# The second FFN product in fp32r passes with w2 stationary, on one core

**Trace summary.** The page is one execution under the profiler, slowest core; times in us unless marked ns, Lnnn a source line. Parts: engine busy times, 40 slices in busy tenths (PEclk is TensorE's granted clock), DMA queues, the critical chain, the costliest instruction groups (busy, mean ns, idle before and its releaser), DMA issues.

```text
span 4559.4 us, 84082 instructions
## 1 busy us (share of the span) xinstructions
PE 4349.3 (95%) x27204; PEld 3622.5 (79%) x27204; DVE 2980.2 (65%) x8881; ACT 2273.6 (50%) x4162; POOL 1566.1 (34%) x1541
## 2 busy tenths in 40 slices
PE   3499999999999999999999999999999999999999
PEld 2388888878878887888888788878878888888887
DVE  5866766667666666666667667667667666667531
ACT  3445555445545455555455555445555455555432
POOL 0233233333234332234333234332234332234341
PEclk8699999999999999999999999999999999999999
DMA  4444444344434444444444344444334444344321
GB/s 136 135 154 159 132 133 135 121 158 160 133 118 135 135 158 154 132 131 130 135 158 158 120 133 135 136 159 152 132 124 131 143 158 146 130 134 135 99 93 38
DMA packets 436400, 615.43 MB, mean 135 GB/s; under 512 B 42705, under 2 KB 314771, under 8 KB 435885
## 3 DMA queue, kind: packets, MB, share of 16 engines
q1 hardware_dynamic: 362156, 473.69, 32.9%
q0 software_dynamic: 73728, 135.56, 8.2%
HBM read 339.41 MB, written 337.64 MB: 148 GB/s over the span
## 4 chain that ended last, share of the span: by engine, by line
PE 81%; DVE 9%; ACT 6%; issue 3%; DMA 0%; SPq 0%; DVEq 0%; POOL 0%; ACTq 0%; POOLq 0%
PE psum L595 34%; PE psum L580 28%; PE psum L455 11%; PE psum L544 3%; ACT T L634 3%; PE psum L494 3%; PE psum L593 1%; ACT un L658 1%; DVE above L861 1%; DVE count L866 1%; DVE T L800 1%; DVE xs_lo L909 1%; ACT g L672 1%; DVE y_out L922 1%; ACT xs_hi L665 1%
## 5 line engine op out<-in xcount | busy, mean ns | idle before, releaser
L595 PE MATMUL psum<-w,g 128*128 128x256 f32 x8192 | 1982.9, 382 | 0.0
L595 PEld LDWEIGHTS psum<-w,g 128*128 128x128 f32 x8192 | 1531.0, 190 | 259.7 <-issue 36.2
L672 ACT ACTIVATE g<-psum,fb 128x512 f32<-128x512 f32 x1024 | 704.2, 688 | 1556.8 <-PE psum L580 1556.8
L422 POOL DMA_INDIRECT x_table<-T,index x1024 | 1017.7, 994 | 888.6 <-issue 866.2
L434 POOL DMA_INDIRECT out<-y_out,row_id x512 | 547.2, 1069 | 2101.5 <-DVE y_out L922 1952.7
L580 PE MATMUL psum<-xs_hi,w_hi 128*128 128x512 f32 x2048 | 958.6, 468 | 4.6 <-issue 2.7
L580 PE MATMUL psum<-xs_hi,w_lo 128*128 128x512 f32 x2048 | 811.3, 396 | 0.0
L580 PE MATMUL psum<-xs_lo,w_hi 128*128 128x512 f32 x2048 | 810.5, 396 | 0.0
L782 DVE BATCH_NORM_STATS2 stats<-T 128x6 f32<-128x256 f32 x1024 | 360.5, 413 | 282.9 <-ACT T L625 280.0
L634 ACT ACTIVATE T<-T,offset,rstd 128x256 f32<-128x256 f32 x1024 | 528.1, 592 | 0.0
L825 DVE SCALAR_TENSOR_TENSOR branch<-psum,coef,branch 128x512 f32<-128x512 f32 x512 | 365.2, 748 | 243.6 <-ACT branch L651 243.1
(11 more groups left out here) (117 smaller groups left out, 3532.8 us busy)
## 6 DMA issues: line engine op xcount, KB each, us to landing
T<-x_tokens SPq DMA_DIRECT2D x256, 512.0 KB, 5.5
X<-x SPq DMA_DIRECT2D x256, 512.0 KB, 4.3
out<-T SPq DMA_DIRECT2D x256, 512.0 KB, 3.5
rows<-x_table SPq DMA_DIRECT2D x128, 520.0 KB, 3.5
x_table<-T,index POOLq DMA_INDIRECT x1024
out<-y_out,row_id POOLq DMA_INDIRECT x512, 4.3
T<-ffn_w SPq DMA_DIRECT2D x1, 1024.0 KB, 5.3
w<-ffn_w SPq DMA_DIRECT2D x1, 1024.0 KB, 7.8
```

The costliest lines, as they stand in the source:

```text
L422: pool.indirect_dma_start(x_table[q], IndirectOffsetOnAxis(ap=index[:, j:j + 1], axis=0), T[q][:, j, :], None, bounds_check=CHOSEN - 1, oo ...
L595: m = nc.tensor.matmul(y_ps[half][:, (i % 2) * C:(i % 2 + 1) * C], g[r][:, tokens(i, P)], w2[:, h, :], start=False, stop=(h == HB - 1), sk ...
L672: nc.scalar.activation(g[g_place(p.q, s)][:], bank[:], ACT.Gelu_apprx_tanh, bias=fb1[:, h:h + 1]).then_inc(s_g, 1)
```

**Timings so far.**

| quantity | value |
|---|---|
| median of 3 runs | 4564.66 us (4562.96 to 4564.93) |
| profiled execution, its time | 4561.23 us |
| profiled execution, its span | 4559.4 us |
| TensorE busy | 4349.3 us, 95% |
| VectorE busy | 2980.2 us, 65% |
| ScalarE busy | 2273.6 us, 50% |
| GpSimd busy | 1566.1 us, 34% |
| mean granted TensorE clock | 0.984 |
| chain that ended last | TensorE 81%, VectorE 9%, ScalarE 6%, issue 3% |
| second product (L595) | 8192 records, 1982.9 us |
| first product (L580) | 6144 records, 958.6 + 811.3 + 810.5 us |
| gelu (L672, ScalarE) | 1024, mean 688 ns |
| copy into xs_hi, 512 wide (L665, ScalarE) | 256, mean 587 ns |
| dense scaling of T (L800, VectorE) | 1024, 351.9 us |

**Task.**

```python
x = x + conv_ref(ln_c(x))                  # 32 images, 256 channels, 64 x 64 = 4096 tokens
t = to_tokens(x)                           # [32, 4096, 256]
u = ln_t(t)
weights = u @ wr + br                      # router
idx = top_k(weights, 2048)[:2047]          # the tokens that go through the FFN
h = gelu(u[idx] @ w1 + b1)                 # 256 -> 1024
y = (h @ w2 + b2) * weights[idx]           # 1024 -> 256
t = t + (scatter(y at idx) + u)
```

**Modification.** The second product takes w2 as the stationary side, split into w2_hi and w2_lo, and g as the moving side, 512 wide, split into g_hi (a copy by ScalarE) and g_lo (a subtraction by VectorE): three fp32r passes for each half of the output channels. Its result has channels on partitions, so ScalarE copies it to SBUF with the bias added, TensorE transposes it back, and VectorE adds it into the rows in place, from which the scatter now reads. The second product lags by three steps instead of two; half of the dense scaling (ZS) moves from VectorE to ScalarE; each of the four 512-token groups has rows of its own.

```diff
-LAG = 2
-G_RING = 3
+LAG = 3
+G_RING = 2
+HI_RING = 4
+LO_RING = 3
...
-AT = dict(LT=-88.5, LTd=2, N1=-84, N1d=2, N1M=-68.5, NORM=-67, NORMd=1.1, SUM=-58, SE=-57.5,
+AT = dict(LT=-92.5, LTd=2, N1=-88, N1d=2, N1M=-72.5, NORM=-70.5, NORMd=1.5, SUM=-58, SE=-57.5,
...
-        put("FS", f, POOL=t + hb + 2.5)
+        put("YT", f, ACT=t + hb + LAG - 0.5, PE=t + hb + LAG + 0.5, DVE=t + hb + LAG + 1)
+        put("FS", f, POOL=t + hb + LAG + 2)
...
-        put("ZS", k, DVE=t)
+        put("ZS", k, **{"DVE" if k < chunks // 2 else "ACT": t})
...
             def second_product(b, q, s):
-                h, f, r = s % HB, s // HB, g_place(q, s)
-                pe.wait_ge(s_g, STEPS * b + s + 1)
-                for i in range(4):
-                    half = i // 2
-                    if h == 0 and i % 2 == 0:
-                        if later(b, 1) or f > 0:
-                            pe.wait_ge(s_y, 2 * (FCHUNKS * b + f) - 1 + half)
-                        nc.tensor.matmul(y_ps[half][:], ones_r[:], b2_pair[:], start=True, stop=False,
-                                         skip_group_check=True)
-                    m = nc.tensor.matmul(y_ps[half][:, (i % 2) * C:(i % 2 + 1) * C], g[r][:, tokens(i, P)],
-                                         w2[:, h, :], start=False, stop=(h == HB - 1), skip_group_check=True)
-                    if h == HB - 1 and i % 2 == 1:
+                h, f, hi, lo = s % HB, s // HB, g_hi[s % HI_RING], g_lo[place(q, s, LO_RING)]
+                pe.wait_ge(s_glo, STEPS * b + s + 1)
+                for half in range(HALVES):
+                    if h == 0 and (later(b, 1) or f > 0):
+                        pe.wait_ge(s_ychan, HALVES * (FCHUNKS * b + f - 1) + half + 1)
+                    for n, (w, v) in enumerate(((w2_hi, hi), (w2_hi, lo), (w2_lo, hi))):
+                        m = nc.tensor.matmul(y_ps[half][:], w[:, h, half * P:(half + 1) * P], v[:],
+                                             start=(h == 0 and n == 0), stop=(h == HB - 1 and n == 2))
+                    if half or h == HB - 1:
                         m.then_inc(s_mm2, 1)
...
+                elif kind == "YT":
+                    pe.wait_ge(s_ychan, HALVES * (FCHUNKS * b + k + 1))
+                    for i in range(2):
+                        bank = bank_of(p, job, i)
+                        for n in range(2):
+                            for h in range(HALVES):
+                                t = flip_block(bank[:, n * C + h * P:n * C + (h + 1) * P],
+                                               y_chan[:, h, tokens(2 * i + n, P)], start=(n + h == 0), stop=True)
+                        t.then_inc(s_ytok, 1)
...
+                    for h in range(HALVES):
+                        act.wait_ge(s_mm2, (HB + 1) * (FCHUNKS * b + k) + HB + h)
+                        nc.scalar.activation(y_chan[:, h, :], y_ps[h][:], ACT.Identity,
+                                             bias=fb2[:, h:h + 1]).then_inc(s_ychan, 1)
...
             def period(p):
+                ffn = 0 in p.offsets
                 for s in range(STEPS):
-                    if 0 in p.offsets:
+                    fresh = g[place(p.q, s, G_RING)]
+                    if ffn:
                         act.wait_ge(s_h, STEPS * p.b + s + 1)
-                        bank, h = h_ps[s % 2], s % HB
-                        nc.scalar.activation(g[g_place(p.q, s)][:], bank[:], ACT.Gelu_apprx_tanh,
+                        if s >= G_RING or -1 in p.offsets:
+                            act.wait_ge(s_glo, STEPS * p.b + s - G_RING + 1)
+                        h = s % HB
+                        nc.scalar.activation(fresh[:], h_ps[s % 2][:], ACT.Gelu_apprx_tanh,
                                              bias=fb1[:, h:h + 1]).then_inc(s_g, 1)
-                    for job in p.jobs("ACT", 2 * s) + p.jobs("ACT", 2 * s + 1):
+                    for job in p.jobs("ACT", 2 * s):
                         stage(p, job)
-
-            act.wait_ge(s_const, DMA * 16)
+                    if ffn:
+                        act.wait_ge(s_g, STEPS * p.b + s + 1)
+                        nc.scalar.copy(g_hi[s % HI_RING][:], fresh[:]).then_inc(s_ghi, 1)
+                    for job in p.jobs("ACT", 2 * s + 1):
+                        stage(p, job)
...
+            def low_half(b, q, s):
+
+                dve.wait_ge(s_ghi, STEPS * b + s + 1)
+                if s >= LO_RING:
+                    dve.wait_ge(s_mm2, products(b, s - LO_RING))
+                elif later(b, 1):
+                    dve.wait_ge(s_mm2, products(b - 1, STEPS + s - LO_RING))
+                nc.vector.tensor_tensor(g_lo[place(q, s, LO_RING)][:], g[place(q, s, G_RING)][:],
+                                        g_hi[s % HI_RING][:].bitcast(F32), ALU.subtract).then_inc(s_glo, 1)
...
+                    if s == 0 and -1 in p.offsets:
+                        low_half(*p.image(-1), STEPS - 1)
+                    if s > 0 and 0 in p.offsets:
+                        low_half(*p.image(0), s - 1)
```

More of the change, by code:

```diff
@@ L91, in bank_uses @@
         for job in plan_["PE"][slot]:
-            if job[1] in offsets and job[0] in ("XT", "N2", "CV", "NORM"):
+            if job[1] in offsets and job[0] in ("XT", "YT", "N2", "CV", "NORM", "RANK1"):
                 uses += [job + (h,) for h in range(2)]
-            elif job[1] in offsets and job[0] in ("TK", "RANK1"):
+            elif job[1] in offsets and job[0] == "TK":
                 uses.append(job + (0,))
@@ L137, in metaformer_kernel @@
         w1_lo = sb("w1_lo", [P, HALVES, H], F32R)
-        w2 = sb("w2", [P, HB, C], F32)
+        w2_hi = sb("w2_hi", [P, HB, C], F32R)
+        w2_lo = sb("w2_lo", [P, HB, C], F32R)
         g = [sb(f"g{r}", [P, CHUNK], F32) for r in range(G_RING)]
-        rows = [sb(f"rows{r}", [P, 4, ROW], F32) for r in range(2)]
-        row_id = [sb(f"row_id{r}", [P, 4], U32) for r in range(2)]
+        g_hi = [sb(f"g_hi{r}", [P, CHUNK], F32R) for r in range(HI_RING)]
+        g_lo = [sb(f"g_lo{r}", [P, CHUNK], F32R) for r in range(LO_RING)]
+        rows = [sb(f"rows{f}", [P, 4, ROW], F32) for f in range(FCHUNKS)]
         un = sb("un", [P, 4, C], F32)
+        y_chan = un[:].rearrange("p i c -> p (i c)").rearrange("p (h t) -> p h t", h=HALVES)
         xs_hi = [sb(f"xs_hi{r}", [P, HALVES, CHUNK], F32R) for r in range(2)]
         xs_lo = [sb(f"xs_lo{r}", [P, HALVES, CHUNK], F32R) for r in range(2)]
-        y_out = [sb(f"y_out{r}", [P, 4, C], F32) for r in range(2)]
         branch = [sb(f"branch{r}", [P, CHUNK], F32) for r in range(2)]
@@ L167, in metaformer_kernel @@
         fb1 = sb("fb1", [P, HB], F32)
+        fb2 = sb("fb2", [P, HALVES], F32)
         stats = [sb(f"stats{n}", [P, BLOCKS, 6], F32) for n in range(2)]
@@ L244, in metaformer_kernel @@
         s_zc = sem("s_zc")
-        s_zs = sem("s_zs")
+        s_zd = sem("s_zd")
+        s_za = sem("s_za")
         s_cnt = sem("s_cnt")
@@ L250, in metaformer_kernel @@
         s_scat = sem("s_scat")
-        s_rows = [sem(f"s_rows{r}") for r in range(2)]
+        s_rows = [sem(f"s_rows{f}") for f in range(FCHUNKS)]
         s_un = sem("s_un")
@@ L257, in metaformer_kernel @@
         s_g = sem("s_g")
+        s_ghi = sem("s_ghi")
+        s_glo = sem("s_glo")
         s_mm2 = sem("s_mm2")
+        s_ychan = sem("s_ychan")
+        s_ytok = sem("s_ytok")
         s_y = sem("s_y")
-        s_fs = [sem(f"s_fs{r}") for r in range(2)]
+        s_fs = [sem(f"s_fs{f}") for f in range(FCHUNKS)]
         s_chain = sem("s_chain")
@@ L331, in tokens, with products, place @@
             return slice(k * n, (k + 1) * n)
-        def g_place(q, s):
-            return (q * STEPS + s) % G_RING
-        stage_area = T[1][:].rearrange("p j c -> p (j c)")
+        def products(b, s):
+            return (HB + 1) * (FCHUNKS * b + s // HB) + s % HB + (2 if s % HB == HB - 1 else 1)
+        def place(q, s, ring):
+            return (q * STEPS + s) % ring
+        stage_area = T[TURN - 1][:].rearrange("p j c -> p (j c)")
         w1_raw = stage_area[:, 0:HALVES * H].rearrange("p (h m) -> p h m", h=HALVES)
+        w2_raw = stage_area[:, HALVES * H:HALVES * H + HB * C].rearrange("p (h c) -> p h c", h=HB)
         ones_sq = stage_area[:, 6 * H:6 * H + P]
         tri_f = stage_area[:, 6 * H + P:6 * H + 2 * P]
-        b2_raw = stage_area[:, 6 * H + 2 * P:6 * H + 2 * P + 2 * C]
         @block.sync
@@ L348, in _ @@
             for dst, width in ((ident[:], P), (tri_f, P), (digits[:].rearrange("p k d -> p (k d)"), 4 * DIGITS),
-                               (group_mask[:], KGROUPS), (pair_mask[:], 2), (spare[:], EXTRA), (out_row[:], BLOCKS), (pick[:], 4)):
+                               (group_mask[:], KGROUPS), (spare[:], EXTRA), (out_row[:], BLOCKS), (pick[:], 4)):
                 sp.dma_start(dst, consts[:, n:n + width]).then_inc(s_const, DMA)
@@ L377, in period @@
                             elif b == 1 and k == 0:
+                                sp.wait_ge(s_stat[0], 1)
```

(95 more changed lines are left out.)

43 lines of the change are left out of this document (17 added, 26 removed).

**Forecast.** The prediction took TensorE to bound the kernel. From 4565 us it took off 135 us of TensorE work and added 25 us of new waits, giving about 4455 us, with a range of 4340 to 4570 us.

**Effect.** The kernel now needs 2.3% less time.

The changed kernel takes 4460.38 us (median of 4 runs, 4457.4 to 4460.69) against 4564.8 us: a ratio of 0.977, with a 95% interval of 0.9756 to 0.9785. It is faster by 104 us; 4455 us was forecast.

What follows compares the result with a forecast made beforehand.

Steps and rivals of the forecast that it cites:

- The pace of the passes: In each FFN step's second product, six fp32r passes take 1.39 us in place of eight passes at 1.54 us.
- The slow start comes back: Where transposes or small products stand between second and first product: 25 to 30 places an image at 0.15 us, 130 us.
- Turning y back and dropping the bias products: On TensorE: transposes of y add at most 134 us; 256 bias products at 0.23 us go, saving 59 us.
- TensorE's work in all: Over the whole run, TensorE alone gains some 135 us from passes, slow starts, bias products and transposes together.
- VectorE's and ScalarE's loads: Splits, y copies and moved scaling: VectorE about +17 us an image (113 of 138), ScalarE about +32 (106 of 138).
- neither becomes the bound on average: VectorE at 113 and ScalarE at 106 us of 138 an image stay below the bound, though both run in order.
- 25 us of new waits: On TensorE over the run: second product waits for VectorE and ScalarE, gelu for the subtraction two steps back; 25 us allowed.
- The strongest counter-case: VectorE falls behind where convolution, top-k and scaling bunch; TensorE stalls 6 us an image, about 4620 us; slower given 0.15.

**Why the prediction came out so close with two of its terms wrong.**

The main cause of the gain is the cheaper passes of the second product. Eight fp32 records of 256 columns cost TensorE 1.73 us a step, and six fp32r passes of 512 columns 1.38. With the fp32 passes put back in the changed kernel, TensorE's busy time rose by 308 us and the kernel took 4684.76 us instead of 4460.38, 119 us slower than the kernel before. The gain of the passes is thus over twice what the whole change brought; the rest was given back, in 152 us of new waits of TensorE and in the work of turning y back.

- **The pace of the passes: right.** The prediction took 0.23 us for one fp32r pass and 1.39 us for six; the trace has 1.38. The Trainium skill, page "FP8 and Floating Point Precision", section "TensorE Precision Notes", says that true fp32 runs as four passes through the array. As an estimate from that, 4 x 4 x 256 = 4096 columns against 6 x 512 = 3072 would be 1.33 to 1; the traces come near it with 1.73 to 1.38 us, 1.25.
- **"The slow start comes back": wrong, 130 us.** The prediction read the 0.42 us of the first fp32r pass as a toll for entering the first product, owed again wherever transposes or small products stand in between, and took 130 us off the gain for it (its gain of 338 us is also mis-added: 0.15 + 0.19 us in 1024 steps is 348). It is the tail of the fp32 work in front. The trace of the kernel before already had the counter-example:

```profile
2023.20 1.89 PE L595 MATMUL psum<-w,g 128*128 128x256 f32 x8
2024.93 0.17 PE L553 MATMUL psum<-count,ones_b 128*128 128x15 bf16 x1
2024.96 0.48 PE L580 MATMUL psum<-xs_hi,w_hi 128*128 128x512 f32 x1
```

  With another product behind it the same fp32 group takes 1.73 us to the next start, instead of the 1.54 that it shows when an fp32r pass follows and is drawn 0.19 us early. Nor is this peculiar to that product: where transposes follow the eight records, the next start also comes after 1.73 us (247 places), and after 1.54 where an fp32r pass does (211 places). The 0.19 us belonged to the second product at every place, so all 1024 steps gain about 0.35 us. Behind that product the first fp32r pass takes 0.31 us (2024.96 to 2025.27), and it takes the same 0.31 us behind transposes and a count in the changed kernel (2005.19 to 2005.50): 0.08 us above its pace. The second product now pays that behind transposes and counts, but its fp32 form paid there too: 1.64 us instead of 1.54 behind a small product. So no new toll is owed.
- **Turning y back and dropping the bias products: nearly right.** The prediction took +134 and -59 us, 75 in all. With the fp32 passes put back, TensorE works 55 us more than before; eight transposes at 0.87 us, 128 times, are 111 us, and 111 less 59 is 52.
- **TensorE's work in all: forecast -133 us, measured -253.** The passes give 358 us and the bias products 59, turning y back costs 111: 306 us less work at an unchanged clock. The prediction had no term for the clock, and passes at half of it cost 41 us more than before. That leaves 265 us. The difference to the forecast is mostly the toll that does not exist, partly hidden by the clock.
- **VectorE's and ScalarE's loads: nearly right.** Forecast +17 and +32 us an image; over the whole run they grew by 13.7 and 29.8 us an image (VectorE 2980.2 to 3418.2 us, ScalarE 2273.6 to 3226.9). The base was read a little too high, since the stretch of 142.5 us taken for one image holds 904 of TensorE's instructions, and an image has 850. That neither becomes the bound on average is right too, and says little.
- **"25 us of new waits": wrong, measured 152 us.** TensorE waits 6.3 us in an ordinary image instead of 1.7. The prediction looked for the waits at g_lo, and there TensorE has none (gelu does wait for the subtraction, 142 us in all, but ScalarE has the time). It waits mostly at small products whose inputs VectorE makes one after another. In the first product of the top-k counts, 2.45 us more in an ordinary image, two causes show: VectorE's chain ahead of it holds two subtractions of 0.68 us and is 1.39 us longer, and TensorE arrives 1.06 us sooner. A third cause lies outside the splits: the second of the two rank products, which place the chosen tokens, got a PSUM bank of its own, for which the prediction has no term, and waits there 36.8 us in all. With the subtraction cut to 64 columns the time fell by 73 us (52 of them idle time), with the copy cut so by 44 (19 of them idle time), with the two rank products in one bank by 33, and with all three by 136. With the fp32 passes put back, 68 us of the new idle time remain, 37 of them at that second bank. The other 83 us come only with the shorter steps, which bring TensorE to the same products earlier. The Trainium skill, page "VectorE: DVE Perf Modes", section "The TRN2 errata", has (N + 151) / 0.96 for an fp32 tensor_tensor add, for this subtraction an estimate of 691 ns at N = 512; the trace has 682, and 216 at 64 columns, where the same formula gives 224.

So it was luck that the number came out 5 us off: two errors of 120 and 127 us with opposite signs met, too little saved on TensorE and too little lost in waiting. The strongest counter-case, stalls of 6 us an image because VectorE falls behind where its jobs bunch, priced at 4620 us, was nearly true (4.6 us more in an ordinary image, of which 1.19 have to do with the bank), and the kernel was still faster because the saving was nearly twice as large.

What stays open: with both splits short and the rank products in one bank, 54 us of the added idle time remain, 33 of them at the top-k counts, where TensorE still arrives 0.9 us sooner at the first one. No run put the lag, the moved dense scaling or the shifted places of the norm jobs back alone, so their parts in that are not known.

**What to carry to other kernels.**

When a change takes work off the busiest engine and puts other work on engines that are 65% busy, don't budget the new waits by average load. List the places where the busy engine needs the end of a chain of small operations on another engine, and add to each the new instructions that stand in that chain and the time by which the busy engine now arrives sooner. List as well every PSUM bank that changed its user, since a new user waits for the old one's reader. Before pricing a slow first matmul as a switching cost, compare the same group with different followers: the distance between two starts can hide part of the work in front. And a forecast that lands on the number can do so by errors that cancel, which only busy and idle time taken apart will show.

**What the runs showed of the hardware.**

The granted clock of TensorE fell from 0.984 to 0.971 on average. The loss sits mostly behind the longer waits. Behind the 3.10 us wait of the ordinary image, which ends at 1434.32, four passes run at full speed (0.33 us for the first, then 0.23), and then eight at half the clock. The first line below is where the slow ones begin; the second has the engines' busy time in that stretch, and 0.66 in it is the granted clock.

```profile
1435.46 0.62 PE L608 MATMUL psum<-xs_hi,w_lo 128*128 128x512 f32 x1
```

```profile
1434.40:1437.80 3.40, 3.40 (x11) 2.73 (x12) 3.29 (x11) 1.65 (x3) 0.00 (x0) 0.66 1.01 296
```

From 1435.46 to 1438.87 a pass starts every 0.43 us instead of 0.23 (the granted clock is at the lower of its two levels, 1.2 instead of 2.4 GHz). Over the steady part of the run such passes cost about 4 us in the kernel before, 45 in the changed one, and 22 with the short subtraction, counted in TensorE's timeline as distances of 0.40 to 0.46 us less 0.232. That is 41 us of lost clock within the busy time; a wait of this length therefore costs more than its own length, and the short subtraction's 73 us were 52 of waiting and about 23 of clock. The Trainium skill, page "TensorE: Matmul & The Clock Gate", section "The HAM clock gate", says that idleness throttles the array to half rate and activity releases it; the trace agrees, with 0.43 against 0.23 us a pass behind a wait of 3.10 us.
